# Reordering the work in front of the first step of a masked-attention kernel, head by head

## The chip, the cores and the metric

The kernel runs on one core of a Trainium2 chip. The metric is device time in microseconds (us) of one execution; lower is better. The core has five engines that this text names: TensorE (PE, matrix products), VectorE (DVE), ScalarE (ACT), GpSimd (POOL) and SyncE (SP), which here only issues transfers. SP's transfers run on DMA queue q1, those issued by POOL on q0; both share 16 DMA engines.

## The reference

One graph-attention layer with four heads, a residual and a layer norm, for 8 graphs of 1024 nodes with 128 features. About one adjacency entry in 64 is set.

```python
Q = einsum('bnd,hde->bhne', x, Wq); K = ... Wk; V = ... Wv       # 4 heads of 32
scores = einsum('bhne,bhme->bhnm', Q, K) / sqrt(32)
scores = where(adj[:, None] > 0, scores, -inf)
heads = einsum('bhnm,bhme->bhne', softmax(scores, axis=-1), V)
x = layernorm(x + concat(heads) @ Wo.T + bo)
```

## The kernel before

**Tiling.** A step is half a graph: 512 rows (nodes n), in four blocks of 128 (c = 0 to 3). There are 16 steps (STEPS), two to a graph. In a step the scores come transposed, [128 nodes m] x [512 nodes n], one tile for each of 8 groups of m and 4 heads: 32 tiles (`scores`, L477). A tile starts from the transposed mask (`mask_cols`), put into the accumulator by PE (L476), ACT (L575) or DVE (L622). ACT takes the exponential (L566), PE multiplies with the values (L487), and so on to the output.

**Row maxima ahead of the step.** The exponential needs each row's maximum. For a block c and a head h, PE computes the untransposed 128 x 1024 scores into one of two PSUM buffers (`job`, L502, two matmuls), and DVE reduces them with the mask to a column of `row_max` (L631). That is item `("max", step ahead, c, h)`; a step needs sixteen. When the sixteen of a step are done, DVE transposes `row_max` (item `shift`, L641), SP stores it to memory (L389, `shift_dram`) and loads it into one row of `q_stack` (item `shift_row`, L394), where the scores matmul subtracts it. The first scores matmul of a step waits for that load and for all four transposed masks (L463, L464).

**Stacks.** For precision q and k are split into high and low parts (`q_hi`, `q_lo`, `k_hi`, `k_lo`; items `copy` on ACT, `low` on DVE) and laid above each other for each head in `q_stack` and `k_stack`. Item `("fill", "q" or "k", h)` is three DMAs of 128 KB from SBUF to SBUF (L331). In front of step 0 the q fills are issued by SP and the k fills by POOL; later all are issued by SP. A max job waits for the stacks of its head (`stacks_full`); only the first block does, as the later ones come behind it.

**Masks.** Adjacency comes in blocks of 128 x 1024 int32, 512 KB (`adj_in`, two buffers). ACT turns a block into `mask` (item `mask`, L601), after which SP can load the next block into the same buffer (L373, L377). SP transposes each mask block by DMA (item `cols`, L384) into `mask_cols`.

**Order.** `order(s)` gives one list of items for each step, and every engine walks the same list and takes its own part of each item. An engine works strictly in order, and it waits by semaphores. For step -1, everything in front of step 0, the list is `BEFORE`; for steps 1 to 14 it is `TABLE`, filtered by whether the step is odd or even. So where an item stands in `BEFORE` fixes SP's queue, PE's jobs, DVE's reductions and ACT's masks at once:

```python
BEFORE = ([("adj",), ("q",), ("mask", 1, 0), ("copy", "q"), ("k",), ("mask", 1, 1), ("copy", "k"), ("low", "q"),
           ("low", "k"), ("weights",)]
          + [("fill", which, h) for which in "qk" for h in range(H)]
          + [("more_adj",), ("v",), ("copy", "v"), ("mask", 1, 2), ("mask", 1, 3)]
          + [("max", 1, c + i, h) for c in (0, 2) for h in range(H) for i in range(2)]
          + [("cols", 1, c) for c in range(NB)]
          + [("mask", 2, 0), ("shift",), ("shift_row",), ("max", 2, 0, 0), ("max", 2, 0, 1), ("mask", 2, 1)])
```

Of the kernel before, what the change touches and what calls it, by code (L numbers as in the profile page):

```python
# [18 lines left out]

TABLE = [
    (0, ("cols", 1, 0)), (0, ("fill", "k", 2)), (0, ("fill", "q", 0)), (0, ("cols", 1, 1)), (1, ("fill", "k", 0)),
    (1, ("max", 1, 1, 0)), (2, ("max", 1, 1, 1)), (3, ("values", 6)), (3, ("fill", "k", 1)), (3, ("fill", "q", 1)),
    (3, ("max", 1, 1, 2)), (4, ("mask", 1, 2)), (6, ("max", 1, 1, 3)), (7, ("drain",)), (7, ("values", 7)),
# [2 lines left out]
    (15, ("cols", 1, 2)), (15, ("max", 1, 3, 0)), (16, ("max", 1, 3, 1)), (17, ("values", 1)), (17, ("fill", "q", 3)),  # L27
    (18, ("recip",)), (18, ("max", 1, 3, 2)), (18, ("fill", "k", 3)), (19, ("max", 1, 3, 3)), (20, ("shift",)),
    (20, ("cols", 1, 3)), (20, ("shift_row",)), (21, ("norm", 2)), (21, ("add", 1)), (21, ("add", 2)),
    (22, ("add", 3)), (22, ("v",)), (22, ("q",)), (22, ("mask", 2, 0)), (22, ("copy", "q")), (22, ("low", "q")),  # L30
    (23, ("k",)), (23, ("values", 2)), (23, ("copy", "v")), (23, ("copy", "k")), (24, ("low", "k")),
    (24, ("divide",)), (24, ("project",)), (25, ("values", 3)), (25, ("mask", 2, 1)), (26, ("add", 5)),
    (26, ("stats",)), (26, ("add", 6)), (26, ("max", 2, 0, 0)), (28, ("max", 2, 0, 1)), (28, ("values", 4)),
    (28, ("values", 5)), (29, ("max", 2, 0, 2)), (31, ("add", 7)), (31, ("pow",)), (31, ("max", 2, 0, 3)),
]

# [22 lines left out]
]  # L60

BY_VECTOR = ((7, 9, 17, 25, 26, 28, 29),
             (4, 8, 25),
             (2, 3, 7, 8, 9, 10, 11, 13))

VECTOR_ADDS = (3,)
# [1 line left out]

BY_SCALAR = ((4, 5, 6, 10, 11, 14, 16, 18, 22, 23, 30),
             (3, 5, 6, 9, 10, 11, 12, 18, 19, 20, 24, 26, 27, 29, 30, 31),
             (12, 14, 15, 16, 19, 27, 30, 31))

EARLY = ((4, 6, 11, 18, 22, 23, 30),
         (3, 6, 10, 12, 20, 27, 31),
         (12, 14, 15, 16, 27, 30))

def build_kernel(nc, x, x_cols, adj, wq, wk, wv, wo_t, bo, out):
    B, N, E = x.shape
    H = wq.shape[1] // 32
# [23 lines left out]
    BEFORE = ([("adj",), ("q",), ("mask", 1, 0), ("copy", "q"), ("k",), ("mask", 1, 1), ("copy", "k"), ("low", "q"),
               ("low", "k"), ("weights",)]
              + [("fill", which, h) for which in "qk" for h in range(H)]  # L110
              + [("more_adj",), ("v",), ("copy", "v"), ("mask", 1, 2), ("mask", 1, 3)]
              + [("max", 1, c + i, h) for c in (0, 2) for h in range(H) for i in range(2)]
              + [("cols", 1, c) for c in range(NB)]
              + [("mask", 2, 0), ("shift",), ("shift_row",), ("max", 2, 0, 0), ("max", 2, 0, 1), ("mask", 2, 1)])
    AFTER = ([("denoms",), ("turn", "denoms"), ("values", LAST, MT - 1), ("recip",), ("drain",), ("norm", 2)]
             + [("divide", c) for c in range(NB)] + [("project",), ("stats",), ("pow",), ("norm", 1)])

    def order(s):

        if s < 0:  # L120
            return BEFORE
        if s == STEPS:
            return AFTER
        after = {j: [] for j in range(TILES)}
        for j, item in FIRST_TABLE if s == 0 else LAST_TABLE if s == LAST else TABLE:
            kind, arg = item[0], item[1] if len(item) > 1 else None
# [63 lines left out]
    with ExitStack() as ctx:  # L190
        def sb(name, shape, dt):
            return ctx.enter_context(nc.sbuf_tensor(name, shape, dt))
# [14 lines left out]
        mask = sb("mask", [P, NB, N], BF16)  # L207
# [10 lines left out]
        values = [sb(f"values{i}", [P, MT, P], F32) for i in range(2)]  # L218
# [16 lines left out]
        stats = sb("stats", [P, NB, 6], F32)  # L235
# [216 lines left out]
        def _(pe):  # L452
            pe.wait_ge(qk_weights_loaded, 32)

            def part(s, item, n):
                kind = item[0]
                if kind == "scores":
                    t = item[1]
                    mt, h = t // H, t % H
# [35 lines left out]
                if kind == "max":  # L495
                    c, h = item[2:]
                    to = s + item[1]
                    if c == 0 and to % 2 == 0:
                        stacks_full(pe, to // 2, h)
                    q_t, k_t = q_stack[(to // 2) % 2], k_stack[(to // 2) % 2]  # L500
                    for i in range(2):
# [241 lines left out]
```

## Time and profile before

| | us |
|---|---|
| median of 3 runs | 579.7 |
| lowest, highest | 577.78, 579.77 |
| the profiled execution | 576.85 |
| its span in the profile | 574.9 |
| busy in the span: PE, DVE | 540.6, 473.9 |
| busy in the span: ACT, POOL | 492.7, 449.9 |

The profile is of one execution that is 2.85 us faster than the median. All times in the text count from the start of its span. A row of a timeline merges neighbouring instructions of one kind; its first number is the start, the second the length, and in brackets stands the idle time of the engine just before and what ended it.

### The profile page before, as it was taken

Reading aid. Unit: us, or ns where it says so; the run is one execution under the profiler, and the core shown is the slowest. Engines: PE = TensorE matmul, PEld = TensorE weight load, DVE = VectorE, ACT = ScalarE, POOL = GpSimd, SP = SyncE. Lnnn points to the kernel's source line nnn. Section 1 sums busy time; section 2 is a strip of 40 time slices with the busy share of each in tenths; the row PEclk is TensorE's granted clock in tenths of the full one; section 3 lists DMA queues with packets and bytes.
Section 4 is the critical chain, followed back from the end, with each engine's and each line's share of the span. In section 5 each row is a group of like instructions: output and inputs, shape, how many; then the busy total and the mean of one; then the engine's idle time right before and its main releaser. Section 6 shows DMA issues by size and latency. Waiting matters only on the chain.

```text
span 574.9 us, 9504 instructions
## 1 busy us (share of the span) xinstructions
PE 540.6 (94%) x2798; PEld 266.1 (46%) x2844; DVE 473.9 (82%) x841; ACT 492.7 (86%) x860; POOL 449.9 (78%) x203
## 2 busy tenths in 40 slices
PE   5397999999999999999999999999999999999993
PEld 2233444445454454445454454445454454444331
DVE  1396988988899888988899888988899888989594
ACT  3034889999998999999999999999999999998890
POOL 5400668698988979798988979798988989899935
PEclk9557999999999999999999999999999999999998
DMA  3997792488826893579826995589926993622011
GB/s 139 216 252 192 173 216 78 132 176 215 221 61 177 216 242 86 141 185 217 224 58 175 227 231 88 135 194 218 216 66 170 213 226 72 185 57 56 2 36 38
DMA packets 111490, 89.44 MB, mean 156 GB/s; under 512 B 75984, under 2 KB 93008, under 8 KB 111440
## 3 DMA queue, kind: packets, MB, share of 16 engines
q1 hardware_dynamic: 110576, 87.13, 62.1%
q0 software_dynamic: 576, 1.57, 1.2%
q8 instruction: 24, 0.39, 0.3%
q14 instruction: 26, 0.21, 0.1%
q10 hardware_dynamic: 288, 0.13, 0.1%
HBM read 42.40 MB, written 4.46 MB: 82 GB/s over the span
## 4 chain that ended last, share of the span: by engine, by line
PE 82%; issue 6%; POOL 4%; DMA 2%; ACT 2%; DVE 1%; SPq 1%; POOLq 0%; DVEq 0%; ACTq 0%
PE scores L477 23%; PE job L502 21%; PE heads_acc L487 19%; PE scores L476 6%; PE job L508 5%; PE job L531 4%; PE job L515 2%; PE job L543 2%; POOL prob_sums L345 2%; DMA q_stack<-q_hi 1%; POOL y_norm L429 1%; SPq L331 1%; ACT probs L566 1%; DMA wk_sb<-wk 1%; POOL concat L434 1%
## 5 line engine op out<-in xcount | busy, mean ns | idle before, releaser
L631 DVE CUSTOM_DVE_ANT_0 masked_scores<-job,mask 128x1024 bf16<-128x1024 f32 x256 | 303.8, 1221 | 35.8 <-PE job L502 35.2
L566 ACT ACTIVATE probs<-scores 128x512 f32<-128x512 f32 x512 | 284.0, 600 | 32.7 <-PE scores L477 24.6
L477 PE MATMUL scores<-q_stack,k_stack 97*128 97x512 f32 x512 | 233.3, 501 | 6.0 <-DVE scores L622 3.2
L345 POOL TENSOR_TENSOR prob_sums<-prob_sums,probs 128x2048 f32<-128x2048 f32 x45 | 206.8, 4596 | 16.2 <-ACT probs L566 11.4
L345 POOL TENSOR_TENSOR prob_sums<-probs 128x2048 f32<-128x2048 f32 x30 | 139.1, 4635 | 82.3 <-ACT probs L566 79.6
L502 PE MATMUL job<-k_stack,q_stack 96*128 96x512 f32 x512 | 172.9, 423 | 11.4 <-DMA k_stack<-k_lo 5.9
L477 PEld LDWEIGHTS scores<-q_stack,k_stack 97*128 97x128 f32 x512 | 99.1, 194 | 97.9 <-issue 48.1
L575 ACT ACTIVATE scores<-mask_cols 128x512 f32<-128x512 bf16 x243 | 141.0, 614 | 2.1
L487 PE MATMUL heads_acc<-probs,values 128*32 128x512 f32 x1024 | 133.4, 603 | 0.0
L502 PEld LDWEIGHTS job<-k_stack,q_stack 96*128 96x128 f32 x512 | 98.7, 200 | 50.4 <-DVE row_max L631 26.6
L601 ACT ACTIVATE mask<-adj_in,masked 128x1024 bf16<-128x1024 int32 x64 | 73.3, 1148 | 22.4 <-DMA adj_in<-adj 16.1
L476 PE MATMUL scores<-mask_cols,minus_ident 128*128 128x512 bf16 x166 | 65.1, 392 | 0.0
L622 DVE TENSOR_SCALAR scores<-mask_cols 128x512 f32<-128x512 bf16 x57 | 38.9, 691 | 27.8 <-ACT probs L566 26.6
L429 POOL TENSOR_SCALAR y_norm<-y,moments,rstd 128x128 f32<-128x128 f32 x60 | 48.9, 828 | 1.5
L476 PEld LDWEIGHTS scores<-mask_cols,minus_ident 128*128 128x128 bf16 x212 | 20.7, 98 | 60.3 <-issue 30.1
L487 PEld LDWEIGHTS heads_acc<-probs,values 128*32 128x32 f32 x1024 | 21.7, 108 | 50.1 <-ACT probs L566 29.4
L345 DVE TENSOR_TENSOR prob_sums<-prob_sums,probs 128x2048 f32<-128x2048 f32 x18 | 42.6, 2369 | 0.3 <-ACT probs L566 0.2
L531 PE MATMUL job<-prob_sums,ones 128*32 128x512 f32 x256 | 30.4, 592 | 0.0
L508 PE MATMUL job<-x_t,wq_sb 128*128 128x512 f32 x32 | 17.0, 655 | 6.3 <-DMA wk_sb<-wk 6.3
L434 POOL TENSOR_TENSOR concat<-heads_sum,recips 128x512 f32<-128x512 f32 x15 | 21.2, 1413 | 0.5 <-DVE recips L665 0.5
L631 DVE DVE_READ_ACCUMULATOR2_ANT row_max<- 128x1 f32 x256 | 21.2, 83 | 0.0
L646 DVE TENSOR_TENSOR q_lo<-job,q_hi 128x1024 fp32r<-128x1024 f32 x8 | 9.8, 1225 | 10.6 <-ACT q_hi L596 10.4
(45 smaller groups left out, 261.8 us busy)
## 6 DMA issues: line engine op xcount, KB each, us to landing
adj_in<-adj SPq DMA_DIRECT2D x64, 512.0 KB, 3.9
q_stack<-q_hi SPq DMA_DIRECT2D x64, 128.0 KB, 3.4
k_stack<-k_hi SPq DMA_DIRECT2D x56, 128.0 KB, 2.5
x_t<-x_cols SPq DMA_DIRECT2D x8, 512.0 KB, 4.8
q_stack<-q_lo SPq DMA_DIRECT2D x32, 128.0 KB, 3.4
x_res<-x SPq DMA_DIRECT2D x16, 256.0 KB, 4.1
out<-y_norm SPq DMA_DIRECT2D x16, 256.0 KB, 2.6
k_stack<-k_lo SPq DMA_DIRECT2D x28, 128.0 KB, 2.5
```

The lines of the kernel that those rows point to most:

```text
L345: ops.tensor_tensor(prob_sums[:, i].rearrange("p h n -> p (h n)"), before.rearrange("p h n -> p (h n)"), probs[:, g % RING].rearrange("p h ...
L429: nc.gpsimd.tensor_scalar(y_norm[:, to % 2, c, :], y[:, c, :], moments[:, c, 0:1], rstd[:, c:c + 1], ALU.subtract, ALU.mult).then_inc(norm ...
L476: nc.tensor.matmul(bank[:], minus_ident[:], mask_cols[:, s % 2, mt, :], start=True, stop=False)
L477: nc.tensor.matmul(bank[:], k_stack[par][:, h, mt * P:mt * P + P], q_stack[par][:, half, h, :], start=False, stop=True, skip_group_check=t ...
L487: last = nc.tensor.matmul(heads_acc[DK * h:DK * h + DK, :], values[(at // 2) % 2][:, g, DK * h:DK * h + DK], probs[:, g % RING, h, :], sta ...
L502: last = nc.tensor.matmul(job[slot][:, i * HALF:i * HALF + HALF], q_t[0:SHIFT_ROW, to % 2, h, c * P:c * P + P], k_t[0:SHIFT_ROW, h, i * HA ...
L508: last = nc.tensor.matmul(job[slot][:, i * HALF:i * HALF + HALF], (wq_sb if kind == "q" else wk_sb)[:], x_t[:, i * HALF:i * HALF + HALF], ...
L531: last = nc.tensor.matmul(job[slot][DK * h:DK * h + DK, 0:HALF], ones[:], summand[:, h, :], start=(i == 0 and s < STEPS), stop=(i == len(s ...
L566: nc.scalar.activation(probs[:, (t // H) % RING, t % H, :], scores[(s * TILES + t) % 3][:], ACT.Exp, scale=SCALE).then_inc(probs_ready, 1)
L575: nc.scalar.mul(scores[(s * TILES + u) % 3][:], mask_cols[:, s % 2, u // H, :], -1.0).then_inc(seeded_by_act, 1)
L601: nc.scalar.activation(mask[:, c, :], adj_in[:, c % 2, :], ACT.Relu, scale=-MASKED, bias=masked[:]).then_inc(masks_made[c], 1)
L631: nc.vector.tensor_tensor_reduce(out=masked_scores[:, slot, :], in0=job[slot][:], in1=mask[:, c, :], scale=1.0, scalar=LOWEST, op0=ALU.sub ...
```

## The change

`BEFORE` becomes a list written out in full. The jobs of step 0 no longer go by pairs of blocks with the heads inside, but by heads: head 2 with blocks 1, 2, 0, 3; head 1 with blocks 2, 0, 3, 1; two of head 0, three of head 3, and so on. The q fills go 2, 1, 0, 3, the k fills 3, 2, 0, 1. The adjacency loads, masks 2 and 3 and the transposes (`cols`) stand between the fills. The v copy stands behind masks 2 and 3. Mask (2, 0), the first of step 1, stands behind `shift` and in front of `shift_row`. A max job in front of step 0 now waits for its stacks whatever its block. TABLE becomes two tables, for odd and for even steps, each with those items that the filter in order() let through in such a step; outside the part in front of step 0 the instructions of every engine stay in the order they had.

```diff
+BEFORE = [
+    ("q",), ("mask", 1, 0), ("k",), ("adj",), ("weights",), ("more_adj",), ("copy", "q"), ("mask", 1, 1),
+    ("low", "q"), ("v",), ("fill", "q", 2), ("copy", "k"), ("low", "k"), ("max", 1, 1, 2), ("fill", "q", 1),
+    ("max", 1, 2, 2), ("mask", 1, 2), ("fill", "k", 3), ("fill", "q", 0), ("cols", 1, 0), ("fill", "q", 3),
+    ("max", 1, 0, 2), ("max", 1, 3, 2), ("max", 1, 2, 1), ("max", 1, 0, 1), ("cols", 1, 2), ("cols", 1, 1),
+    ("fill", "k", 2), ("mask", 1, 3), ("max", 1, 3, 1), ("fill", "k", 0), ("max", 1, 1, 1), ("max", 1, 0, 0),
+    ("max", 1, 3, 0), ("max", 1, 1, 3), ("max", 1, 2, 3), ("max", 1, 3, 3), ("cols", 1, 3), ("fill", "k", 1),
+    ("max", 1, 0, 3), ("copy", "v"), ("max", 1, 2, 0), ("max", 1, 1, 0), ("shift",), ("mask", 2, 0), ("max", 2, 0, 0),
+    ("shift_row",), ("mask", 2, 1), ("max", 2, 0, 1),
+]
...
-        for j, item in FIRST_TABLE if s == 0 else LAST_TABLE if s == LAST else TABLE:
+        for j, item in FIRST_TABLE if s == 0 else LAST_TABLE if s == LAST else EVEN_TABLE if s % 2 == 0 else TABLE:
...
-                    if c == 0 and to % 2 == 0:
+                    if (c == 0 or s < 0) and to % 2 == 0:
                         stacks_full(pe, to // 2, h)
```

On PE the row-maximum jobs come right after q, k and v. Before, the first six of them (two matmuls each; the number behind `stacks_loaded` is the head) stand like this:

```order
L502 MATMUL job<-k_stack,q_stack 128x512 [waits stacks_loaded0,first_k_loaded0,job_free1]
L502 MATMUL job<-k_stack,q_stack 128x512
L502 MATMUL job<-k_stack,q_stack 128x512 [waits job_free0]
L502 MATMUL job<-k_stack,q_stack 128x512
L502 MATMUL job<-k_stack,q_stack 128x512 [waits stacks_loaded1,first_k_loaded1,job_free1]
L502 MATMUL job<-k_stack,q_stack 128x512
L502 MATMUL job<-k_stack,q_stack 128x512 [waits job_free0]
L502 MATMUL job<-k_stack,q_stack 128x512
L502 MATMUL job<-k_stack,q_stack 128x512 [waits stacks_loaded2,first_k_loaded2,job_free1]
```

After, at the same place:

```order
L524 MATMUL job<-k_stack,q_stack 128x512 [waits stacks_loaded2,first_k_loaded2,job_free1]
L524 MATMUL job<-k_stack,q_stack 128x512
L524 MATMUL job<-k_stack,q_stack 128x512 [waits stacks_loaded2,first_k_loaded2,job_free0]
L524 MATMUL job<-k_stack,q_stack 128x512
L524 MATMUL job<-k_stack,q_stack 128x512 [waits stacks_loaded2,first_k_loaded2,job_free1]
L524 MATMUL job<-k_stack,q_stack 128x512
L524 MATMUL job<-k_stack,q_stack 128x512 [waits stacks_loaded2,first_k_loaded2,job_free0]
L524 MATMUL job<-k_stack,q_stack 128x512
L524 MATMUL job<-k_stack,q_stack 128x512 [waits stacks_loaded1,first_k_loaded1,job_free1]
```

A head feeds four jobs now instead of two before the next head's stacks are asked for, and the first head asked for is 2.

On SP, between the last q fill and the load of the shift row, before:

```order
L377 DMA adj_in<-adj 128x1024 [waits masks_made0]
L377 DMA adj_in<-adj 128x1024 [waits masks_made1]
L358 DMA x_t<-x_cols 128x1024 [waits hi_ready,v_ready]
L373 DMA adj_in<-adj 128x1024 [waits masks_made2]
L373 DMA adj_in<-adj 128x1024 [waits masks_made3]
L384 DMA_TRANSPOSE mask_cols<-mask 128x8x128 [waits masks_made0]
L384 DMA_TRANSPOSE mask_cols<-mask 128x8x128 [waits masks_made1]
L384 DMA_TRANSPOSE mask_cols<-mask 128x8x128 [waits masks_made2]
L384 DMA_TRANSPOSE mask_cols<-mask 128x8x128 [waits masks_made3]
L373 DMA adj_in<-adj 128x1024 [waits masks_made0]
L389 DMA shift_dram<-shift_rows 128x32 [waits shift_rows_ready]
L394 DMA q_stack<-shift_dram 1x64x32 [waits shift_stored]
```

After, the same stretch is shorter:

```order
L406 DMA_TRANSPOSE mask_cols<-mask 128x8x128 [waits masks_made2]
L406 DMA_TRANSPOSE mask_cols<-mask 128x8x128 [waits masks_made1]
L395 DMA adj_in<-adj 128x1024 [waits masks_made3]
L406 DMA_TRANSPOSE mask_cols<-mask 128x8x128 [waits masks_made3]
L380 DMA x_t<-x_cols 128x1024 [waits hi_ready,v_ready]
L411 DMA shift_dram<-shift_rows 128x32 [waits shift_rows_ready]
L395 DMA adj_in<-adj 128x1024 [waits masks_made0]
L416 DMA q_stack<-shift_dram 1x64x32 [waits shift_stored]
```

The loads behind masks 0 and 1 now stand in front of all q fills, the one behind mask 2 in the middle of them, and one transpose in front of the last. The load that waits for the first mask of step 1 has moved from in front of the shift's store to between its store and its load.

## Rows read from the trace of the kernel before

**Rows 1.** The page, part 4: shares of the chain of waits, by engine.

```profile
PE 82%; issue 6%; POOL 4%; DMA 2%; ACT 2%; DVE 1%; SPq 1%; POOLq 0%; DVEq 0%; ACTq 0%
```

**Rows 2.** Timeline of PE, 12 to 50: start, length, instructions, [idle before].

```profile
20.48 2.05 PE L502 MATMUL job<-k_stack,q_stack 96*128 96x512 f32 x4 [5.87 <-DMA k_stack<-k_lo]
...
27.76 2.05 PE L502 MATMUL job<-k_stack,q_stack 96*128 96x512 f32 x4 [2.19 <-DMA q_stack<-q_hi]
...
43.01 2.37 PE L502 MATMUL job<-k_stack,q_stack 96*128 96x512 f32 x4 [0.18 <-DVE row_max L631]
48.06 0.99 PE L477 MATMUL scores<-q_stack,k_stack 97*128 97x512 f32 x1 [2.68 <-issue]
```

**Rows 3.** Timeline of DVE, 20 to 45.

```profile
21.71 1.23 DVE L631 CUSTOM_DVE_ANT_0 masked_scores<-job,mask 128x1024 bf16<-128x1024 f32 x1 [7.39 <-PE job L502]
...
41.72 1.23 DVE L631 CUSTOM_DVE_ANT_0 masked_scores<-job,mask 128x1024 bf16<-128x1024 f32 x1 [0.17 <-PE job L502]
...
42.87 1.22 DVE L631 CUSTOM_DVE_ANT_0 masked_scores<-job,mask 128x1024 bf16<-128x1024 f32 x1
44.02 0.08 DVE L631 DVE_READ_ACCUMULATOR2_ANT row_max<- 128x1 f32 x1
```

**Rows 4.** Timeline of SP's queue (issuing only), 20 to 50.

```profile
26.40 0.64 SPq L331 DMA_DIRECT2D q_stack<-q_hi  x1
...
34.45 7.28 SPq L384 DMA_TRANSPOSE mask_cols<-mask  x4
41.77 0.58 SPq L373 DMA_DIRECT2D adj_in<-adj  x1
44.38 0.33 SPq L389 DMA_DIRECT2D shift_dram<-shift_rows  x1
45.86 0.60 SPq L394 DMA_DIRECT2D q_stack<-shift_dram  x1
```

**Rows 5.** DMA issues, 45.5 to 46.4; last column: us to landing.

```profile
q_stack<-shift_dram SPq DMA_DIRECT2D x1, 8.0 KB, 2.1
```

**Rows 6.** Windows: stretch, busy times of PE, PEld, DVE, ACT, POOL, PEclk, DMA share, GB/s.

```profile
4.00:8.00 4.00, 1.72 (x2) 0.84 (x3) 0.00 (x0) 1.21 (x1) 3.94 (x2) 1.00 0.97 369
...
40.00:44.00 4.00, 3.64 (x7) 1.50 (x6) 3.83 (x7) 2.19 (x2) 0.00 (x0) 0.50 0.98 203
```

**Rows 7.** Timeline of POOL: the last DMA of its first, second and fourth fill.

```profile
15.86 0.49 POOL L331 DMA_DIRECT2D k_stack<-k_lo  x1
...
17.30 0.49 POOL L331 DMA_DIRECT2D k_stack<-k_lo  x1
...
20.19 0.49 POOL L331 DMA_DIRECT2D k_stack<-k_lo  x1
```

**Rows 8.** DMA issues, 15.8 to 16.3.

```profile
k_stack<-k_lo POOLq DMA_DIRECT2D x1, 128.0 KB, 4.5
```

**Rows 9.** DMA issues, 17.2 to 17.7.

```profile
k_stack<-k_lo POOLq DMA_DIRECT2D x1, 128.0 KB, 6.1
```

**Rows 10.** DMA issues, 20.1 to 20.6.

```profile
k_stack<-k_lo POOLq DMA_DIRECT2D x1, 128.0 KB, 7.0
```

**Rows 11.** DMA issues, 26 to 28.

```profile
q_stack<-q_hi SPq DMA_DIRECT2D x1, 128.0 KB, 2.9
```

**Rows 12.** DMA queues, 22 to 23: packets, MB, share of 16 engines.

```profile
q0 software_dynamic: 117, 0.32, 106.5%
q1 hardware_dynamic: 5, 0.00, 2.3%
```

**Rows 13.** The page, part 6: 512 KB loads, median us to landing.

```profile
adj_in<-adj SPq DMA_DIRECT2D x64, 512.0 KB, 3.9
...
x_t<-x_cols SPq DMA_DIRECT2D x8, 512.0 KB, 4.8
```

**Rows 14.** Timeline of ACT, 8 to 45.

```profile
11.01 1.15 ACT L601 ACTIVATE mask<-adj_in,masked 128x1024 bf16<-128x1024 int32 x1
...
40.33 2.19 ACT L601 ACTIVATE mask<-adj_in,masked 128x1024 bf16<-128x1024 int32 x2 [6.28 <-DMA mask_cols<-mask]
```

More of the change, by code:

```diff
@@ L21 @@
 TABLE = [
+    (0, ("cols", 1, 0)), (0, ("cols", 1, 1)), (1, ("max", 1, 1, 0)), (2, ("max", 1, 1, 1)), (3, ("values", 6)),
+    (3, ("max", 1, 1, 2)), (4, ("mask", 1, 2)), (6, ("max", 1, 1, 3)), (7, ("drain",)), (7, ("values", 7)),
+    (7, ("denoms",)), (8, ("turn", "denoms")), (8, ("max", 1, 2, 0)), (10, ("max", 1, 2, 1)), (10, ("values", 0)),
+    (11, ("max", 1, 2, 2)), (13, ("max", 1, 2, 3)), (13, ("mask", 1, 3)), (15, ("cols", 1, 2)),
+    (15, ("max", 1, 3, 0)), (16, ("max", 1, 3, 1)), (17, ("values", 1)), (18, ("recip",)), (18, ("max", 1, 3, 2)),
+    (19, ("max", 1, 3, 3)), (20, ("shift",)), (20, ("cols", 1, 3)), (20, ("shift_row",)), (21, ("norm", 2)),
+    (21, ("add", 1)), (21, ("add", 2)), (22, ("add", 3)), (22, ("q",)), (22, ("mask", 2, 0)), (22, ("copy", "q")),
+    (22, ("low", "q")), (23, ("k",)), (23, ("values", 2)), (23, ("copy", "k")), (24, ("low", "k")), (24, ("divide",)),
+    (24, ("project",)), (25, ("values", 3)), (25, ("mask", 2, 1)), (26, ("add", 5)), (26, ("stats",)),
+    (26, ("add", 6)), (26, ("max", 2, 0, 0)), (28, ("max", 2, 0, 1)), (28, ("values", 4)), (28, ("values", 5)),
+    (29, ("max", 2, 0, 2)), (31, ("add", 7)), (31, ("pow",)), (31, ("max", 2, 0, 3)),
+]
+EVEN_TABLE = [
     (0, ("cols", 1, 0)), (0, ("fill", "k", 2)), (0, ("fill", "q", 0)), (0, ("cols", 1, 1)), (1, ("fill", "k", 0)),
@@ L29 @@
     (20, ("cols", 1, 3)), (20, ("shift_row",)), (21, ("norm", 2)), (21, ("add", 1)), (21, ("add", 2)),
[L30 to L34, printed above, removed]
+    (22, ("add", 3)), (22, ("v",)), (22, ("mask", 2, 0)), (23, ("values", 2)), (23, ("copy", "v")), (24, ("divide",)),
+    (24, ("project",)), (25, ("values", 3)), (25, ("mask", 2, 1)), (26, ("add", 5)), (26, ("stats",)),
+    (26, ("add", 6)), (26, ("max", 2, 0, 0)), (28, ("max", 2, 0, 1)), (28, ("values", 4)), (28, ("values", 5)),
+    (29, ("max", 2, 0, 2)), (31, ("add", 7)), (31, ("pow",)), (31, ("max", 2, 0, 3)),
 ]
@@ L60 @@
 ]
+BEFORE = [
[7 more added lines that the diff above has]
+    ("shift_row",), ("mask", 2, 1), ("max", 2, 0, 1),
+]
 BY_VECTOR = ((7, 9, 17, 25, 26, 28, 29),
              (4, 8, 25),
-             (2, 3, 7, 8, 9, 10, 11, 13))
+             (2, 3, 7, 8, 9, 10, 11, 13),
+             (4, 8, 25))
 VECTOR_ADDS = (3,)
@@ L73 @@
              (3, 5, 6, 9, 10, 11, 12, 18, 19, 20, 24, 26, 27, 29, 30, 31),
-             (12, 14, 15, 16, 19, 27, 30, 31))
[2 rows of a table added]
 EARLY = ((4, 6, 11, 18, 22, 23, 30),
          (3, 6, 10, 12, 20, 27, 31),
-         (12, 14, 15, 16, 27, 30))
+         (12, 14, 15, 16, 27, 30),
+         (3, 6, 10, 12, 20, 27, 31))
 def build_kernel(nc, x, x_cols, adj, wq, wk, wv, wo_t, bo, out):
@@ L107, in build_kernel @@
     JOBS = ("max", "q", "k", "v", "sums", "denoms", "project")
[L108 to L114, printed above, removed]
     AFTER = ([("denoms",), ("turn", "denoms"), ("values", LAST, MT - 1), ("recip",), ("drain",), ("norm", 2)]
@@ L306, in of_step @@
         def of_step(sets, s):
-            return sets[0 if s == 0 else 2 if s == LAST else 1]
+            return sets[0 if s == 0 else 2 if s == LAST else 3 if s % 2 == 0 else 1]
         def written(sets, s, t):
```

2 rows, old and new, of the table BY_SCALAR are left out of this document.

## The prediction

> **What bounds the kernel now.** Read the chain of waits first [rows 1]: over the whole span TensorE (PE) holds 82% of it, so the sixteen steps are bound by PE's own work. Of the change nothing touches them: outside the part in front of step 0 each engine has the same instructions in the same order (TABLE is only split into one table for odd and one for even steps, and each keeps what the filter in order() let through). So the question is one number: when does the first scores matmul of step 0 start? It is 48.06 us after the span's start [rows 2], and since PE is busy almost without a gap from there on, whatever it moves, the end moves with it.
>
> Then read PE's timeline up to there [rows 2]. Three things are seen. The first row-maximum job starts at 20.48, ended in its wait by a fill of k_stack. The fifth starts at 27.76, having waited 2.19 for a fill of q_stack. From then on jobs come in pairs, 2.37 of PE work and 0.18 of waiting on VectorE (DVE), and the last pair starts at 43.01. DVE's timeline [rows 3] shows the other side: it starts at 21.71, one reduction lasts 1.15 (42.87 - 41.72), and the last accumulator read ends at 44.02 + 0.08 = 44.10, which I call T. With pairs of 2.37 + 0.18 = 2.55 and a last one of 44.10 - 41.72 = 2.38, sixteen jobs without a stall would take 7 x 2.55 + 2.38 = 20.2; they took 44.10 - 21.71 = 22.4, so stalls between the first heads cost 2.2. Then comes the shift: stored from 44.38, loaded back into q_stack from 45.86 [rows 4], landing 2.1 later [rows 5], at 47.96, just ahead of 48.06. Nothing else is late there: the last transposed mask was issued before 41.77 [rows 4]. So the head is: stacks land, then sixteen jobs, then the shift's round trip.
>
> PE's clock matters for the middle part. The granted clock is 1.00 (2.4 GHz) in 4 to 8; PE then does nothing from about 14.6 until the stacks land, and in 40 to 44 it is 0.50 (1.2 GHz), though PE is busy 3.64 of 4 [rows 6].
>
> **The change part by part.**
>
> Term 1, which stacks the first job needs. Before, the first job needs head 0, which is first in both fill queues. After, it needs head 2, which is first on SyncE's queue (q) but second on GpSimd's (k goes 3, 2, 0, 1). GpSimd's three DMAs for its first head end with a k_lo issued at 15.86 that takes 4.5, so 20.36; the PE job starts 0.12 later. The k_lo of its second head is issued at 17.30 and takes 6.1, so 23.40; that of its fourth at 20.19 takes 7.0, so 27.19 [rows 7 to 10]. Nothing moves on GpSimd, k_lo is computed at the same time (masks, q, k and their low parts stand on ScalarE and DVE in the same order up to there), so I take the same landings: first job at 23.40 + 0.12 = 23.52, 3.04 later than before.
>
> What that buys is that nothing waits inside the loop. Head 2 feeds four jobs, which last until 23.52 + 2 x 2.55 = 28.6. Head 1 needs k by then: 27.19, in time by 1.4. Its q fills are the second group on SyncE, but 512 KB of adjacency now stand ahead; that is a little more than the group of three 128 KB fills they stand in for, so they land like the third group of before, which released PE at 27.76 [rows 2], plus the 128 KB more: at the 369 GB/s that loads from HBM reached [rows 6] 0.35, so 28.0. In time by 0.6. Head 0 is wanted at 33.7, head 3 at 23.52 + 5 x 2.55 = 36.3. Before, the last q fill landed at 26.40 + 2.9 = 29.3 [rows 4, 11]. Now two adjacency blocks (512 KB at 369 GB/s, 1.4 each) and one transpose (7.28 / 4 = 1.8 of issuing [rows 4]) are ahead of it too: 29.3 + 1.4 + 1.4 + 1.8 = 33.9, in time by 2.4.
>
> So the loop runs without a stall. DVE starts 1.23 after PE, as before (21.71 - 20.48), at 24.75; seven pair periods later, 42.60, the last pair starts, and it takes 2.38. T becomes 44.98, so **+0.88**: the start costs 3.04, and the stalls of 2.2 go. Bounds: if k of head 2 took only the 4.5 of the first head it would land at 21.8, and the term is 0.88 - 1.6 = -0.7; if it took the 7.0 of the last, 24.3, it is +1.8. I take the row of the same place in the same queue, since GpSimd's transfers have the engines nearly to themselves there: in 22 to 23 its queue took 106.5% of them and SyncE's 2.3% [rows 12].
>
> Term 2, the shift's round trip. In before, the adjacency load that follows mask (2, 0) is issued at 41.77, ahead of the shift. Now mask (2, 0) stands behind the shift in the list, so SyncE issues shift_dram, then 512 KB of adjacency, then shift_row. The issue itself (0.58) is hidden, because SyncE waits for the store until 45.86 anyway. The load is not: it is issued at T + 0.6, a load of adj_in lands 3.9 later in the median [rows 13], so at T + 4.5, and shift_row follows on the same queue. Before it landed at T + 3.86 (47.96 - 44.10). If it has to let the load by, **+0.65**. Bounds: 0, if its 8 KB slip through, and +1.55, with the 4.8 that the x_t loads of the same size take [rows 13]; I take the loads of adj_in themselves. ScalarE has mask (2, 0) ready: its last wait is for the fourteenth job, 2.5 before T, and it takes 1.15 (2.19 for two [rows 14]), so SyncE is not held up by it.
>
> The same page and section say that descriptors on one DMA engine are consumed in ring order, though a later one may finish its write first. That is against the change, and no row of before shows shift_row behind a large load; by it the +0.65 stands, without it the sum would be 0.88.
>
> Edits at nothing. The adjacency of mask 3 is issued when mask 1 is made, at 11.01 + 1.15 = 12.16 [rows 14]; with 4.8 to land, 1.15 for the mask and about 1 for the v copy behind it, ScalarE is done near 19, covered by the wait for stacks until 23.5. So masks 2 and 3 are in time for the jobs of head 2 that now need them early; were one late, DVE would wait for it. The x_t reload goes from behind the q fills to about 36; its reader is the q job of step 0, past 50. The transposes end near 36 to 38 instead of 41.77, with no one waiting. The extra stack waits on PE are already fulfilled.
>
> **Sum:** +0.88 + 0.65 = +1.5 on the profiled run of 576.85, so 578.4 there; on the median of 579.7, **581.2 us**. Single runs spread over 2 us (577.78 to 579.77), so the change is about the size of that spread.
>
> **Rivals.**
>
> Earlier start. GpSimd's second head lands at 21.8 rather than 23.4, because less of SyncE's traffic runs to the same 32 partitions. Then T is 0.7 earlier than before, and with or without term 2 the sum is 0 to -0.7: 579.0 to 579.7. For it: loads from HBM run at 369 GB/s [rows 6] and so leave the engines sooner; against it: [rows 12], where GpSimd's queue had next to no rival.
>
> Warm TensorE. Were the clock at 2.4 GHz in the loop, DVE would set the pace at 2.30 per pair, 8 x 0.25 = 2.0 less, and the first 3 us of step 0 would save up to 1.5: 577.7 to 579.2, with the earlier start 576.1. The loop now has no stall of PE, which speaks for it; but in 40 to 44 PE had none over 0.18 and the clock was 0.50 all the same [rows 2, 6].
>
> Starved stacks (slower). SyncE's queue now carries two adjacency blocks and a transpose between the fills, and it got 2.3% while GpSimd's ran [rows 12]. Each us by which head 1 lands after 28.6, or head 3 after 36.3, is a us at the end. Head 1 has but 0.6 in hand. The transpose is the worst piece: issuing four took 7.28. If one of them comes 1.5 to 3 late the sum is 3.0 to 4.5: 582.7 to 584.2. It decides for "slower" from head 1 at 30.0 or head 3 at 37.7.
>
> **How the numbers follow.** Forecast (both terms within their bounds, no stall) 0.52, own range 579.8 to 583.0; earlier start 0.20; warm TensorE 0.10; starved stacks 0.18. What a measurement of this kernel can tell from no change is about 0.5%, 2.9 us. Faster by more than that: most of the warm case with the earlier start, 0.08. Slower by more: most of the starved case and the forecast's upper end, with the spread of the medians, 0.22. The rest, 0.70, is no change. The range takes in the middle of the warm case and all of the starved one: 577.6 to 584.4.
>
> **What would show it.** Right: first row-maximum job at 23.5, jobs paired every 2.55 without a wait over 0.3, the transpose of row_max at 45.0, first scores at 49.5, an adjacency load issued between the shift's store and its load, everything behind 1.5 later. Wrong: a first job before 22 or a clock above 0.5 before 45 (term 1 too large), shift_row landing within 2.2 of its issue (no term 2), or a wait of PE for a stack at the fifth or the eleventh job.

## The result and the profile after

| | before | changed |
|---|---|---|
| median of 20 runs each, on one chip, us | 578.71 (576.04 to 580.47) | 579.98 (578.22 to 585.09) |
| profiled execution: time, span, mean clock | 576.85, 574.9, 0.966 | 580.07, 578.1, 0.963 |
| first row-maximum job on PE | 20.48 | 24.03 |
| end of the last reduction (T) | 44.10 | 45.49 |
| first scores matmul of step 0 | 48.06 | 51.05 |

The ratio of after to before is 1.0033, with an interval of [1.0019, 1.0047]: slower by some 1.9 us (1.1 to 2.7). Forecast were 1.0026 and +1.5 us. The interval leaves out 1, but the difference is below the 2.9 us that the prediction set as what a measurement of this kernel can tell. One slow execution, of 2904.4 us in experiment 4, stands in no ratio.

The head of the program answers where the time is. PE's timeline, 20 to 56, of the changed kernel (start, length, instructions, idle before), where L524 is L502 of before:

```profile
24.03 2.04 PE L524 MATMUL job<-k_stack,q_stack 96*128 96x512 f32 x4 [10.06 <-DMA k_stack<-k_lo]
26.55 2.37 PE L524 MATMUL job<-k_stack,q_stack 96*128 96x512 f32 x4 [0.47 <-DVE row_max L653]
29.15 2.32 PE L524 MATMUL job<-k_stack,q_stack 96*128 96x512 f32 x4 [0.23 <-DVE row_max L653]
...
44.40 2.37 PE L524 MATMUL job<-k_stack,q_stack 96*128 96x512 f32 x4 [0.18 <-DVE row_max L653]
51.05 0.98 PE L499 MATMUL scores<-q_stack,k_stack 97*128 97x512 f32 x1 [4.29 <-issue]
```

Against [rows 2]: the first job starts 3.55 later, the 2.19 of waiting at the fifth job is gone (0.23 in front of 29.15), and the pairs still take 2.55. The gap in front of the first scores has grown from 2.68 to 4.29. DVE's timeline (25 to 46) shows the loop's two ends, as [rows 3] did:

```profile
25.26 1.22 DVE L653 CUSTOM_DVE_ANT_0 masked_scores<-job,mask 128x1024 bf16<-128x1024 f32 x1 [11.40 <-PE job L524]
...
45.41 0.08 DVE L653 DVE_READ_ACCUMULATOR2_ANT row_max<- 128x1 f32 x1
45.52 0.21 DVE L663 STREAM_TRANSPOSE shift_rows<-row_max 128x32 f32<-128x32 f32 x1
```

From 25.26 to T = 45.41 + 0.08 = 45.49 are 20.23, where before took 22.39. So T moved by 3.55 - 2.16 = +1.39.

The four k_lo issues of GpSimd (answering to [rows 7]), and then the landings of the second and the fourth, from the DMA issues in 16.8 to 17.3 and in 19.6 to 20.2 (answering to [rows 9, 10]):

```profile
15.40 0.49 POOL L353 DMA_DIRECT2D k_stack<-k_lo  x1
16.85 0.49 POOL L353 DMA_DIRECT2D k_stack<-k_lo  x1
18.30 0.49 POOL L353 DMA_DIRECT2D k_stack<-k_lo  x1
19.74 0.49 POOL L353 DMA_DIRECT2D k_stack<-k_lo  x1
```

```profile
k_stack<-k_lo POOLq DMA_DIRECT2D x1, 128.0 KB, 7.1
```

```profile
k_stack<-k_lo POOLq DMA_DIRECT2D x1, 128.0 KB, 9.3
```

16.85 + 7.1 = 23.95 releases the first job. 19.74 + 9.3 = 29.04 is head 1, and the fifth job starts at 29.15: it was just in time. Both transfers took longer than in before (6.1 and 7.0). The queue shares of 16 to 24 (packets, MB, share of 16 engines) say what beside, first after:

```profile
q0 software_dynamic: 372, 1.03, 53.4%
q1 hardware_dynamic: 406, 0.95, 49.6%
```

then before:

```profile
q0 software_dynamic: 446, 1.24, 66.3%
q1 hardware_dynamic: 336, 0.56, 29.5%
```

So SyncE's queue now takes half of the engines, where it took three tenths. The single microsecond of [rows 12], 22 to 23 with 106.5% and 2.3%, wasn't typical of before: in the microsecond ahead of it SyncE's queue had 32.4%, in the one behind it 27.5%.

SP's queue, 45 to 49, where [rows 4] showed store and load of the shift alone:

```profile
45.76 0.33 SPq L411 DMA_DIRECT2D shift_dram<-shift_rows  x1
46.14 0.43 SPq L395 DMA_DIRECT2D adj_in<-adj  x1
47.20 0.60 SPq L416 DMA_DIRECT2D q_stack<-shift_dram  x1
47.84 0.94 SPq L395 DMA_DIRECT2D adj_in<-adj  x1
```

and the two landings, of the DMA issues in 46.1 to 47.0 and in 47.0 to 47.8:

```profile
adj_in<-adj SPq DMA_DIRECT2D x1, 512.0 KB, 4.6
```

```profile
q_stack<-shift_dram SPq DMA_DIRECT2D x1, 8.0 KB, 3.7
```

The load lands at 46.14 + 4.6 = 50.74, and the shift's 8 KB at 47.20 + 3.7 = 50.90, right behind it. In before the 8 KB took 2.1 [rows 5]. From T to the first scores are 5.56, before 3.96: +1.60. Together with the 1.39 the start of step 0 moved by 2.99, and behind it nothing moved: from there to the end of the span are 526.8 before and 527.1 after.

One more thing is seen in the windows, after first (busy times of PE, PEld, DVE, ACT, POOL, then clock, DMA share, GB/s), then before:

```profile
48.00:52.00 4.00, 0.95 (x2) 0.82 (x4) 0.29 (x2) 0.00 (x0) 0.00 (x0) 0.50 0.86 245
52.00:56.00 4.00, 3.14 (x10) 1.68 (x8) 2.57 (x5) 3.76 (x5) 0.00 (x0) 0.69 0.48 150
```

```profile
48.00:52.00 4.00, 3.92 (x9) 2.34 (x10) 1.68 (x3) 2.92 (x4) 0.00 (x0) 0.60 0.80 189
52.00:56.00 4.00, 3.16 (x11) 1.72 (x12) 4.00 (x7) 2.21 (x5) 0.00 (x0) 1.00 0.82 262
```

PE's clock, at half of full speed in the whole loop, returns about 3 us behind the first scores in both kernels (51.2 and 54.5). Experiments 1 to 5 showed that this moment isn't fixed, and it became the second question.

### The profile page after: what moved, and what is told of

It is laid out like the page before. It is cut to its first block, busy times and chain, and to the rows that moved or that the text cites. A ratio compares the mean times of both kernels' runs of the same rounds, so it can differ in the third digit from the quotient of the medians.

```text
span 578.1 us, 9516 instructions
## 1 busy us (share of the span) xinstructions
PE 541.7 (94%) x2798; PEld 265.9 (46%) x2844; DVE 473.9 (82%) x841; ACT 493.0 (85%) x860; POOL 450.1 (78%) x203
## 4 chain that ended last, share of the span: by engine, by line
PE 82%; issue 7%; POOL 5%; DMA 2%; ACT 2%; DVE 1%; POOLq 0%; DVEq 0%; ACTq 0%
PE scores L499 23%; PE job L524 21%; PE heads_acc L509 19%; PE scores L498 6%; PE job L530 5%; PE job L553 4%; PE job L537 2%; PE job L565 2%; POOL prob_sums L367 2%; POOL y_norm L451 1%; DMA k_stack<-k_lo 1%; ACT probs L588 1%; DMA wk_sb<-wk 1%; POOL concat L456 1%; DVE masked_scores L653 1%
## 5 line engine op out<-in xcount | busy, mean ns | idle before, releaser
L524 PE MATMUL job<-k_stack,q_stack 96*128 96x512 f32 x512 | 173.6, 424 | 12.9 <-DMA k_stack<-k_lo 10.1
L524 PEld LDWEIGHTS job<-k_stack,q_stack 96*128 96x128 f32 x512 | 98.5, 200 | 52.7 <-DVE row_max L653 28.0
L644 DVE TENSOR_SCALAR scores<-mask_cols 128x512 f32<-128x512 bf16 x57 | 39.0, 691 | 27.9 <-ACT probs L588 26.6
L565 PE MATMUL job<-wo_sb,concat 128*128 128x128 f32 x128 | 17.0, 275 | 1.6 <-DVE concat L693 1.6
```

The costliest lines, as they stand in the source:

```text
L524: last = nc.tensor.matmul(job[slot][:, i * HALF:i * HALF + HALF], q_t[0:SHIFT_ROW, to % 2, h, c * P:c * P + P], k_t[0:SHIFT_ROW, h, i * HA ...
```

## The experiments

The theory: the cost is the late start of the loop (k of head 2 being second in GpSimd's queue, on engines now shared with adjacency) plus the adjacency load between the shift's store and its load. All kernels were timed in five rounds beside the kernel before. In the lists below, the pieces stand in the order in which they are carried out; experiments 1 to 4 change the changed kernel.

**1. GpSimd fills k in the order in which the jobs ask for it**

```diff
-("fill", "k", 3) ... ("fill", "k", 2) ... ("fill", "k", 0) ... ("fill", "k", 1)
+("fill", "k", 2) ... ("fill", "k", 1) ... ("fill", "k", 0) ... ("fill", "k", 3)
```

> The changed kernel with GpSimd's k fills in the order 2, 1, 0, 3, that of the heads asked for, instead of 3, 2, 0, 1; nothing else. Theory (the place of head 2 in GpSimd's queue sets the start): the first row-maximum job, at 24.03 in the changed kernel, starts when GpSimd's first fill has landed, about 20.3, and the loop ends 3.7 earlier (T 41.8 instead of 45.5), since head 1's k lands near 24 and is wanted at 25.4. Ratio to the kernel before about 0.997 (the changed one: 1.0033). Rival (SyncE's q fills, which now have 512 KB of adjacency ahead, are as late as the k fills): the first job starts at 22.5 or later and at least half of the 3.7 is not gained; ratio 1.000 or more.

PE's timeline, 18 to 48:

```profile
20.13 2.04 PE L524 MATMUL job<-k_stack,q_stack 96*128 96x512 f32 x4 [6.19 <-DMA k_stack<-k_lo]
...
46.89 0.59 PE L498 MATMUL scores<-mask_cols,minus_ident 128*128 128x512 bf16 x1 [4.05 <-issue]
```

The loop starts 3.9 earlier and nothing in it waits: T is 41.56, the first scores 5.33 behind it. So the start hangs on the place of head 2 in GpSimd's queue, as term 1 said. The ratio, 1.0000 [0.9981, 1.0019], is a gain of 1.9 us on the changed kernel's 1.0033, not of 3.9, and short of the 0.997 expected. The profiled run shows the gain in full (its first scores are 4.2 earlier, its span is 4.3 shorter), but at 575.79 it is among the shortest of its twelve: the four with a mean clock of 0.964 have a median of 576.1, the five with 0.959 one of 578.8. So something beside the head is at work.

**2. The shift's load ahead of the adjacency load**

```diff
-("shift",), ("mask", 2, 0), ("max", 2, 0, 0), ("shift_row",), ("mask", 2, 1),
+("shift",), ("shift_row",), ("mask", 2, 0), ("max", 2, 0, 0), ("mask", 2, 1),
```

> The changed kernel with the item shift_row ahead of mask (2, 0), so that SyncE issues the shift's load before the 512 KB adjacency load and not after it. Theory (the load of the shift row lands behind the adjacency load on the same queue): the load lands 2.1 after its issue instead of 3.7, the first scores matmul starts 4.0 after T instead of 5.6, and the kernel is 1.6 us faster than the changed one: ratio to the kernel before 1.0005. Rival (the load is late for another cause, the store or the traffic as a whole): 5.6 after T stays, ratio 1.003.

SP's queue and ACT's timeline, 45 to 54:

```profile
45.37 0.33 SPq L411 DMA_DIRECT2D shift_dram<-shift_rows  x1
46.80 0.60 SPq L416 DMA_DIRECT2D q_stack<-shift_dram  x1
47.45 1.05 SPq L395 DMA_DIRECT2D adj_in<-adj  x2
```

```profile
51.18 1.15 ACT L623 ACTIVATE mask<-adj_in,masked 128x1024 bf16<-128x1024 int32 x1 [0.52 <-DMA adj_in<-adj]
52.98 1.15 ACT L623 ACTIVATE mask<-adj_in,masked 128x1024 bf16<-128x1024 int32 x1 [0.65 <-DMA adj_in<-adj]
```

The shift's load lands 2.1 after its issue, as in before, and the first scores are 3.92 behind T (49.01): term 2 is gone, as it would be if the load ahead in the queue caused it. But the ratio is 1.0039 [1.0021, 1.0057], no better than the change. Two new costs show in the trace: ScalarE now waits for both adjacency loads in step 0 (0.52 and 0.65), and the clock returned at 58, 9 us behind the first scores rather than 3. From the first scores to the next step's row_max transpose it took 27.5, in the changed kernel 25.8.

**3. Both edits**

> Both edits: k fills in the order 2, 1, 0, 3 and shift_row ahead of mask (2, 0). If both theories hold and add up, the first row-maximum job is at 20.3, T at 41.8, the first scores matmul at 45.8 (before: 48.06, changed: 51.05), and the ratio to the kernel before is 0.994. If another wait takes their place (the masks' transposes or a stack of a later head), the first scores matmul comes later than 47 and the ratio is 0.997 or more.

First job at 20.18, T 41.62, first scores 45.48, that is 5.6 earlier than in the changed kernel; ScalarE waits 0.71 and 0.53 for adjacency, and the clock returned at 55.3. The ratio is 0.9977 [0.9961, 0.9994]. The two terms together, undone, turn the loss into a small gain, less than the 0.994 expected. Of the 5.6 only 0.0056, 3.2 us, arrive; 27.9 instead of 25.8 for the first part of step 0 are 2.1 of what is missing.

**4. Mask 2 with the load behind it, and the first transpose, behind the q fills**

```diff
-("mask", 1, 2), ("fill", "k", 3), ("fill", "q", 0), ("cols", 1, 0), ("fill", "q", 3),
+("fill", "k", 3), ("fill", "q", 0), ("fill", "q", 3), ("mask", 1, 2), ("cols", 1, 0),
```

> The changed kernel with the adjacency load that follows mask 2, and the first transpose, behind the last q fill on SyncE's queue instead of among the fills. Theory (bytes on SyncE's queue slow GpSimd's fills, both queues sharing the engines): the k_lo of GpSimd's second fill takes 6.1 to 6.5 instead of 7.1, that of the fourth about 7 instead of 9.3; the first row-maximum job starts 0.6 to 1.0 earlier, at 23.0 to 23.4; ratio about 1.002. Rival (each engine serves the two queues in turn, whatever is queued): the fills take 7.1 and 9.3 as in the changed kernel, the first job stays at 24.0; ratio 1.0033.

With this load and this transpose no longer among the q fills, GpSimd's k_lo transfers took 4.5, 5.2, 6.3 and 6.9, where the changed kernel's took 4.8, 7.1, 8.3 and 9.3; the first job started at 21.64. In 16 to 24 the queues' shares were 73.0% and 30.0%, SyncE's again as low as in before. So the slower fills of the change come from what SyncE's queue carries beside them; load and transpose weren't moved one by one, and it is one profile. The clock returned only at 60.1, and of the 2.6 us of earlier first scores (48.41) nothing reached the time: 1.0027 [1.0009, 1.0046].

**5. Both edits and the masks of step 1 earlier**

Experiment 3, with the last jobs of step 0 in another order (blocks 0 and 1 are done first) and both mask pieces of step 1 put among them, so that their loads run before the shift. Of the new list, this is the part that matters (cut):

```diff
+("max", 1, 0, 3), ("mask", 2, 0), ("max", 1, 1, 3), ("mask", 2, 1), ("max", 1, 2, 0), ...
+("max", 1, 3, 3), ("shift",), ("shift_row",), ("max", 2, 0, 0), ("max", 2, 0, 1),
```

> The kernel of e3 (k fills 2, 1, 0, 3; shift_row in front) with the last eight jobs of step 0 ordered so that blocks 0 and 1 are done before blocks 2 and 3, and masks (2, 0) and (2, 1) as soon as their block is done, so that both adjacency loads of step 1 are issued some 5 us before the shift. Theory (in e3 the late adjacency loads held ScalarE in step 0, 0.71 and 0.53, and with it the pace of PE): both waits go, the first scores matmul stays at 45.5, step 0 (from the transpose of row_max to the next one, 31.70 in e3) shrinks by about 1, ratio to the kernel before about 0.996 (e3: 0.998). Rival (the length of step 0 is set by when TensorE's clock comes back, 51 in before, 50.6 to 60 in the others): no gain beyond 0.5, step 0 long or short as the clock returns late or early.

Windows:

```profile
48.00:52.00 4.00, 3.53 (x9) 1.79 (x8) 2.64 (x5) 3.76 (x5) 0.00 (x0) 0.50 0.33 95
52.00:56.00 4.00, 4.00 (x10) 2.50 (x11) 3.33 (x5) 0.85 (x2) 0.00 (x0) 0.50 1.17 232
56.00:60.00 4.00, 4.00 (x12) 1.95 (x10) 1.79 (x4) 3.38 (x6) 0.00 (x0) 0.98 0.64 133
```

ScalarE waits for no adjacency any more, yet step 0's first part still takes 27.6 (27.9 in experiment 3). PE is busy 3.53 and then 4.00 of 4 at clock 0.50, until 56.2. So most of the missing time looks to be the clock's, which experiment 8 tests. The ratio, 0.9969 [0.9952, 0.9985], can't be told from experiment 3's.

**6. 22 filler matmuls in front of the loop**

Experiments 6 to 12 add matmuls of 128x128 whose result nobody reads. The piece is

```diff
+                if kind == "warm":
+                    for _ in range(item[1]):
+                        nc.tensor.matmul(scores[2][:, 0:P], wq_sb[:], wk_sb[:], start=True, stop=True)
```

and here ("warm", 22) stands behind ("v",) in experiment 5.

> e5 with 22 extra matmuls (128x128 fp32 from the weights, written to a scores buffer that is not yet in use) on TensorE between the v projection and the first row-maximum job, where it did nothing for 6 us and its granted clock fell to 0.50. Theory (the idle gap is what costs the clock, and the loop is then paced by DVE at 2.30 per pair): the clock is 1.00 in the loop's first pairs, pairs take 2.30, T is up to 2.0 earlier, and if the clock stays on, step 0 is some 2 shorter: ratio 0.989 to 0.993. Rival (the loop alone, at full clock busy for only some 55% of the time, does not hold the clock, as the loop at half clock did not win it back): the clock falls again within the loop and at most 0.5 us is gained: ratio as e5.

Windows, 16 to 28 (columns as above):

```profile
16.00:20.00 4.00, 2.82 (x26) 2.63 (x24) 0.00 (x0) 1.20 (x2) 4.00 (x9) 1.00 0.98 235
20.00:24.00 4.00, 2.83 (x7) 1.67 (x8) 2.78 (x5) 0.00 (x0) 0.79 (x2) 0.70 1.03 273
24.00:28.00 4.00, 3.45 (x7) 1.50 (x6) 3.75 (x7) 0.00 (x0) 0.00 (x0) 0.50 1.19 220
```

The clock stayed at full speed until 21.6, then fell although the jobs were running, and came back at 48.9. So the jobs alone don't hold it. Ratio 0.9959 [0.9940, 0.9977], within the interval of experiment 5's.

**7. Fillers before the loop, one behind each job, and 12 at the loop's end**

> e6 with one such extra matmul behind each row-maximum job of the loop and 12 in the gap between the loop and the first scores matmul, so that TensorE is busy throughout the head. If the clock then holds at 1.00 up to step 0, pairs take 2.30 (T at 39.7 instead of 41.5), first scores at 43.6, step 0 at its full pace, 29 or less: ratio 0.988 to 0.991, and the runs spread less, since nothing is left to the moment when the clock comes back. If the clock falls all the same, the extra matmuls cost 0.5 each at half clock, 4 to 8 us in the loop and 3 behind it: ratio 1.005 or more.

Window, 28 to 32:

```profile
28.00:32.00 4.00, 3.33 (x14) 2.48 (x15) 4.00 (x9) 0.00 (x0) 0.00 (x0) 1.00 1.15 208
```

Now the clock is 1.00 until the last 7 us of the span. DVE sets the pace with 2.29 per pair, but the fills bind once more: PE waits 0.78 for a q_hi at 33.24. First scores 45.97 (43.6 expected), step 0's first part 24.5. Ratio 0.9925 [0.9903, 0.9947], just above the 0.988 to 0.991 expected. This is the rival "warm TensorE", brought about by fillers.

**8. Five fillers in the gap behind the loop alone**

Experiment 5 with ("warm", 5) at the very end of the list.

> e5 with 5 extra matmuls on TensorE in the gap between the loop's last job and the first scores matmul alone. Theory (the clock comes back after a stretch of steady work on TensorE, and the gap of some 3 us is what puts it off): the clock returns 1 to 3 us earlier, step 0 is 0.5 to 1.5 shorter than in e5, ratio 0.002 below e5. Rival (the loop's work does not count towards it, the gap changes nothing): the same ratio as e5 within 0.001.

PE's timeline, 41 to 47 (a filler shows as two instructions, so five are x10):

```profile
41.12 2.37 PE L527 MATMUL job<-k_stack,q_stack 96*128 96x512 f32 x4 [0.18 <-DVE row_max L656]
43.28 2.10 PE L515 MATMUL scores<-wk_sb,wq_sb 128*128 128x128 f32 x10
46.08 0.38 PE L498 MATMUL scores<-mask_cols,minus_ident 128*128 128x512 bf16 x1 [0.70 <-issue]
46.10 0.58 PE L499 MATMUL scores<-q_stack,k_stack 97*128 97x512 f32 x1
```

The clock returned at 45, before the first scores, which then took 0.58 rather than 0.99. Step 0's first part is 24.5. Ratio 0.9931 [0.9905, 0.9956], and against experiment 5 that is 0.0038, 2.2 us, for five matmuls in an idle gap. Nothing else differs between the two kernels, so the gain comes with the clock's earlier return.

**9. and 10. The same gap filled in both kernels**

If the clock's return is the same in both, what is left between them is the change alone. The kernel before gets ("warm", 5) behind the last job of its list, the changed one ("warm", 8), its gap being longer.

> The kernel before with 5 extra matmuls on TensorE between the last job in front of step 0 and the first scores matmul, the edit of e8 on the kernel before. Theory (the moment when the clock comes back spreads the runs of every kernel here, and this gap puts it off): the mean granted clock of a run is 0.966 or above in most runs (in the kernel before it is 0.958 to 0.966), step 0 takes 24.5 from its first scores matmul to the next transpose of row_max (25.7 in the profile of before), ratio 0.995 to 0.997. Rival (the clock was already back early in most runs of before): ratio 0.998 or more.

> The changed kernel with 8 extra matmuls in the same gap, which is 4.3 long there. Theory (the change costs what its head is longer, 1.4 for the loop and 1.6 for the shift, and the clock's return only blurs it): against e9 it is 3.0 us slower, a ratio to the kernel before of about 1.001, if e9 is at 0.996. Rival (part of the change's cost is a later return of the clock): the difference to e9 is clearly less than the 1.9 us between the changed kernel and before, under 1 us.

Windows of experiment 10, 48 to 56 (its first scores are at 52.77):

```profile
48.00:52.00 4.00, 4.00 (x18) 3.62 (x16) 2.12 (x4) 0.59 (x1) 0.00 (x0) 0.50 0.57 172
52.00:56.00 4.00, 2.74 (x10) 1.49 (x10) 2.15 (x3) 2.62 (x4) 0.00 (x0) 0.94 0.83 168
```

In the profiles the clock returned just ahead of the first scores (at 47.7 and 52.5), and both kernels take 24.4 for the first part of step 0. The ratios are 0.9977 [0.9958, 0.9996] and 1.0014 [0.9998, 1.0030], 0.0037 or 2.1 us apart; the medians, 575.68 and 579.09, are 3.4 apart. The change alone cost 0.0033. So the clock's return doesn't make up its cost: with the return early in both, a loss of the same size stands. It isn't equal in every run (mean clocks go from 0.961 to 0.968 and from 0.963 to 0.969), and the ratio can't tell 2.1 from 3.0. On the kernel before the fillers alone are worth 0.0023, a little less than the 0.003 to 0.005 expected.

**11. The shift's load first, with the gap filled**

Experiment 2 with ("warm", 5) at the end.

> The kernel of e2 (the changed one with shift_row ahead of mask (2, 0)) with 5 extra matmuls in the gap. Theory (the edit of e2 saves its 1.6 us at the shift, which late returns of the clock hid in e2): 1.0 to 1.6 us faster than e10, ratio about 0.998 if e10 is at 1.001. Rival (what the shift row gains, the adjacency load behind it loses again, since ScalarE waits for it in step 0): the ratio of e10 within 0.001.

First scores 3.91 behind T, in experiment 10 5.45; ScalarE waits for adjacency, 0.69 and 0.56, and step 0's first part takes 25.2 instead of 24.4. Ratio 1.0012 [0.9994, 1.0029], the same as experiment 10's. So of the 1.5 gained at the shift 0.8 is given back. Some 0.35 of this is the clock, which here returned at 50.7, behind the first scores at 49.91: the first of them took 0.93 rather than 0.58. The remaining 0.5 comes behind them, where the adjacency loads are late for ScalarE. Why the rest doesn't show in the ratio isn't settled; 4 of its 12 runs have a mean clock of 0.956 to 0.958, where the profiled one has 0.967 and none of experiment 10's is below 0.963.

**12. Everything warm, and one adjacency load less ahead of the shift**

Experiment 7, with ("mask", 2, 1) behind the shift's load.

> e7 with mask (2, 1) behind shift_row, so that one adjacency load and not two is issued shortly ahead of the shift's store, which in e7 took 2.6 instead of 1.4 to land. Theory (the store waited behind the second load): it lands in 1.5, the first scores matmul starts at 44.9 instead of 46.0 and the ratio is 0.990 to 0.992. Rival (ScalarE then waits for the later load in step 0): ratio of e7, 0.9925, or above.

SP's queue, 40 to 43, and the windows 28 to 32 and 40 to 44:

```profile
40.32 0.33 SPq L411 DMA_DIRECT2D shift_dram<-shift_rows  x1
41.75 0.60 SPq L416 DMA_DIRECT2D q_stack<-shift_dram  x1
42.40 0.58 SPq L395 DMA_DIRECT2D adj_in<-adj  x1
```

```profile
28.00:32.00 4.00, 2.69 (x12) 1.85 (x12) 4.00 (x7) 0.00 (x0) 0.00 (x0) 1.00 1.10 178
40.00:44.00 4.00, 3.64 (x28) 3.41 (x30) 2.64 (x7) 0.00 (x0) 0.00 (x0) 1.00 0.18 29
```

The shift's store is confirmed after 1.4 (2.6 in experiment 7, where an adjacency load ran beside it), and the first scores come 3.95 behind T, not 5.04. They stand at 44.00, 7.0 ahead of the changed kernel's and 2.0 ahead of experiment 7's; the other 0.9 of these 2.0 is an earlier end of the loop, which the edit doesn't account for. The median of five runs is 572.14 (571.75 to 574.15), ratio 0.9907 [0.9888, 0.9926]: faster than both kernels, and the lowest of all, though its interval overlaps those of experiments 7 and 8.

## Why the prediction was right, and where its sizes were off

**The frame held.** PE is bound from the first scores on, and whatever moves them moves the end: 2.99 at the first scores, 3.2 in the span, with the rest of the program unchanged.

**Term 1** was +0.88 and measured +1.39, within its bounds of -0.7 and +1.8. The start cost 3.55 instead of 3.04. GpSimd issued 0.45 earlier, but the transfer took 7.1 and not 6.1. The gain inside the loop was as worked out: 2.16 for 2.2. The step that was off is "so I take the same landings", with [rows 12] as its ground. That microsecond was an exception already in before, where SyncE's queue had 29.5% over 16 to 24, and the next program gave that queue more to send: 49.6%. Experiment 4 shows it from the other side, with transfers back at 5.2 and 6.9. The second transfer alone is weak evidence, since it scatters from profile to profile: 6.1 and 6.3 in the kernels of before and experiment 9, 5.9 to 8.4 in four of the changed order. The fourth is clear: 7.0 in both of the former, 8.7 to 9.4 in the latter.

The Trainium skill ("DMA: Bandwidth & Descriptors", Queues, rings and completion order) has the engines go round-robin between queues with work. Over 16 to 24 the trace of the changed kernel roughly agrees, with 372 packets to 406. What failed was what I drew from it, that loads would slow the fills no more than the q fills had. Worked out from the two views of 16 to 24, a packet of SyncE's queue held an engine for some 0.11 us in before and 0.16 in the changed kernel, so each turn of that queue cost GpSimd's more.

**Term 2** was +0.65 and measured +1.60, a little past its upper bound of 1.55. The mechanism is right, and experiment 2 takes it away with one swap, as does experiment 11. The size failed in "a load of adj_in lands 3.9 later in the median": the one at this place took 4.6, the shift's 8 KB landed 0.16 behind it, and PE came 0.15 later. That median is one of 64 loads, nearly all of other places. That descriptors of one engine are consumed in ring order is what the same section of the Trainium skill says; the trace agrees, in that the small transfer landed at 50.90, after the large one's 50.74.

**The sum.** By the profiles the change costs 3.0, by the ratio 1.9 (1.1 to 2.7), and forecast were 1.5. Both terms were too small in the profiles, so that the sum came as near to the ratio as it did is in part luck. Part of the difference is the choice of the profiled run. Of 35 runs of before beside the first four experiments, 13 have a mean clock of 0.958 and a median of 578.4, and 5 have 0.966 and 576.1. The profiled run of before is one of the latter kind, at 576.85 well under its median of 578.71, while that of the changed kernel lies at its median. The medians differ by 1.3. Experiments 9 and 10, with the clock back early in both, give 2.1 by ratio and 3.4 by medians (and 4.65 at the first scores of their profiles, where the second transfer of experiment 10 took 8.4). More exactly than that the price of 3.0 in the head isn't confirmed.

**Edits at nothing** held: masks 2 and 3 were in time, the transposes had been issued by 33.56, and no one waited for them.

**The rivals.** Earlier start: no, the landing went the other way; but the order of k in GpSimd's queue would have given it (experiment 1). Warm TensorE by itself: no; it stayed at 0.50 through a loop without a stall. Brought about in experiment 7, it gives pairs of 2.29 and 0.0044, 2.5 us, on experiment 5, which has the same order; I had put up to 3.5 on it. Starved stacks: not in the profiled run, but by a hair: k of head 1, which I had in time by 1.4, landed 0.1 before its job started. In the profile of experiment 2 it landed at 28.70 and the fifth job started at 28.75, after a wait of 0.73 (which the profile puts down to VectorE). Its mechanism, fills starved by SyncE's loads, was real, and sat in term 1 instead.

## What to carry to other kernels

Where two queues fill what a loop waits for, put both in the order in which the loop asks, and count what the other queue will carry then, over the whole stretch and not in one microsecond of the trace of before. Nothing large belongs on a queue between a store and the load that hands it back, but what is moved out of there has a deadline of its own, so look at its reader too. If the bounding engine's clock is down, read when it returns before pricing an edit in front of it: a gain of some us in the head can be lost behind it, and a handful of matmuls in an idle gap was worth about as much here (0.0038, experiment 8) as the whole mended reordering without them (0.0031, experiment 5).

## What was not expected of the hardware

The moment at which TensorE's clock returns. In the loop PE was busy 3.57 to 3.82 of every 4 us, and the granted clock stayed 0.50 (1.2 GHz) for over 20 us. In step 0 it returned, but not at a fixed distance from the first scores:

| kernel | first scores | clock back | first scores to next row_max transpose |
|---|---|---|---|
| before | 48.06 | 51.2 | 25.7 |
| changed | 51.05 | 54.5 | 25.8 |
| 1 | 46.9 | 50.7 | 25.8 |
| 2 | 49.0 | 58.0 | 27.5 |
| 3 | 45.5 | 55.3 | 27.9 |
| 4 | 48.4 | 60.1 | 28.8 |
| 5 | 46.95 | 56.2 | 27.6 |
| 6 | 45.5 | 48.9 | 25.8 |
| 8 | 46.1 | 45.0 | 24.5 |
| 9 | 48.1 | 47.7 | 24.4 |
| 10 | 52.8 | 52.5 | 24.4 |
| 11 | 49.9 | 50.7 | 25.2 |

Against a clock that is up already, a return 3 to 4 us behind the first scores costs 1.3 us, one 9 to 12 behind them 3.1 to 4.4 (in experiments 2 and 3 with ScalarE's waits for adjacency in it, in 4 and 5 without). In the four kernels with a return 3 to 4 us behind, it came before PE's first gap there. In the four late ones PE worked 4.45 us without a gap, at 0.50, stood still for 0.47, and got the clock back 4.5 to 7.2 us behind the start of that gap. What decides between early and late is open: no run took these gaps apart. Since the mean clock differs between runs of one kernel too, much of the spread of single runs may lie there; that was argued from the mean clocks alone.

And a price of sharing: the same 128 KB transfer, second in GpSimd's queue, took 5.2 with one load fewer among the q fills of the other queue, 6.1 and 6.3 in two profiles of before's order, and 7.1, 5.9, 8.4 and 7.2 in four profiles of the changed kernel's order (the last three with edits far behind it), which puts the loop's start anywhere from 23.14 to 25.89.
